# Cross-attention on eight cores: score banks by head parity, one accumulator bank, mixing two quarters at a time

### Which function is being tuned?

```python
mu = jnp.mean(input, axis=(1, 2), keepdims=True)
var = jnp.var(input, axis=(1, 2), keepdims=True)
xn = (input - mu) * jax.lax.rsqrt(var + EPS)            # input (n, 64, 256)
xn = xn * gamma[None, :, None] + beta[None, :, None]
q = jnp.einsum('oc,ncs->nos', Wq, xn) + bq[None, :, None]
kv = jnp.einsum('od,nds->nos', Wkv, context) + bkv[None, :, None]
...
att = jax.nn.softmax(jnp.einsum('nhqc,nhkc->nhqk', q * scale, k * scale), axis=-1)
y = jnp.einsum('nhqk,nhkc->nhqc', att, v)
y = y.transpose(0, 1, 3, 2).reshape(n, h * c, s)
out = jnp.einsum('co,nos->ncs', Wo, y) + bo[None, :, None]
return input + out
```

### What was edited?

The scores of one step take two of five banks in turn, so that step k's even heads and odd heads lie in banks 2k and 2k+1 modulo 5, and each bank is released by the exponentials of its own parity. One bank in all accumulates `mix`, which now works off two quarters at steps 4s+4 and 4s+6 and nothing at 4s+5 and 4s+7. A sample's values are projected and copied in one piece, in step 4s+1. VectorE adds output bias and input in one instruction for all samples but the last but one; the next sample's `mix` waits for it. In one step of five the row maxima take two instructions, where the two banks aren't neighbours. The set-up sums, one query item and some fillers move to other banks or steps.

```diff
-SCORE_SLOTS = 2
+SCORE_BANKS = 5
-STEP_FILLERS = {0: 3, 1: 3, 2: 3, 3: 1}
+STEP_FILLERS = {0: 3, 1: 3, 3: 1}
-VALUE_ITEMS = [(s, j) for s in range(B) for j in range(2)]
-VALUE_STEPS = ([1, 2] + [4 * s + 1 + 2 * j for s in range(1, B - 2) for j in range(2)]
-               + [4 * B - 7, 4 * B - 6, 4 * B - 5, 4 * B - 4])
+VALUE_STEPS = [1] + [4 * s + 1 for s in range(1, B - 1)] + [4 * B - 5]
...
+def score_bank(k, o):
+    return (2 * k + o) % SCORE_BANKS
...
-        score_banks = [pb(f"score_banks_{i}", [P, 2, BANK]) for i in range(SCORE_SLOTS)]
+        score_banks = pb("score_banks", [P, SCORE_BANKS, BANK])
-        acc_banks = pb("acc_banks", [P, 2, BANK])
-        acc = [acc_banks[:, i, :] for i in range(2)]
+        acc_bank = pb("acc_bank", [P, BANK])
+        acc = [acc_bank[:, :]] * (B - 1) + [score_banks[:, score_bank(STEPS - 3, 1), :]]
...
-                for i in range(KB // 4):
+                for i in range(KB // 2):
...
-                if k >= SCORE_SLOTS:
-                    pe.wait_ge(exp_ready, k - SCORE_SLOTS + 1)
+                if k >= 2:
+                    pe.wait_ge(exp_ready, 2 * (k - 2) + 1)
...
-                wait_value_copied(pe, 2 * s + (1 if parts[-1] > 0 else 0))
-                if parts[0] == 0 and steps.start == 0 and s >= 2:
-                    pe.wait_ge(y_biased_ready, s - 1)
+                wait_value_copied(pe, s)
+                if parts[0] == 0 and steps.start == 0 and s < B - 1:
+                    if s == 0:
+                        pe.wait_ge(out_bias_ready, 1)
+                    else:
+                        pe.wait_ge(y_ready, s)
...
-            project_queries(3)
...
-                    if s >= 0:
-                        mix(s, slice(0, BLOCKS), [part])
+                    if s >= 0 and part % 2 == 0:
+                        mix(s, slice(0, BLOCKS), [part, part + 1])
                 elif i == STEPS - 3:
-                    mix(B - 2, slice(0, BLOCKS), [1, 2])
-                elif i == STEPS - 2:
-                    mix(B - 2, slice(0, BLOCKS), [3])
+                    mix(B - 2, slice(0, BLOCKS), [2, 3])
...
-            def copy_values(n):
-                s, j = VALUE_ITEMS[n]
-                act.wait_ge(v_summed, n + 1)
-                act.copy(v[:, s, KB // 2 * j:KB // 2 * (j + 1), :, :].rearrange("r (i b) o c -> r b i (o c)", b=2),
-                         shared_banks[:, :, 0:2 * P].rearrange("r b (i x) -> r b i x", i=2)).then_inc(v_copied, 1)
+            def copy_values(s):
+                act.wait_ge(v_summed, s + 1)
+                act.copy(v[:, s, :, :, :].rearrange("r (i b) o c -> r b i (o c)", b=2),
+                         shared_banks[:, :, :].rearrange("r b (i x) -> r b i x", i=KB // 2)).then_inc(v_copied, 1)
...
-                if i >= 2 * BLOCKS and i % BLOCKS == 0:
-                    add_output_bias(i // BLOCKS - 2)
...
-                dve.tensor_reduce(neg_max[:, k, :],
-                                  score_banks[k % SCORE_SLOTS][:, :, :].rearrange("r o (t k) -> r (o t) k", t=2),
-                                  AX.X, ALU.max, negate=True).then_inc(max_ready, 1)
+                if score_bank(k, 0) < score_bank(k, 1):
+                    first = score_bank(k, 0)
+                    dve.tensor_reduce(neg_max[:, k, :],
+                                      score_banks[:, first:first + 2, :].rearrange("r o (t k) -> r (o t) k", t=2),
+                                      AX.X, ALU.max, negate=True).then_inc(max_ready, 1)
+                else:
+                    for o in range(2):
+                        ins = dve.tensor_reduce(neg_max[:, k, 2 * o:2 * o + 2],
+                                                score_banks[:, score_bank(k, o), :].rearrange("r (t k) -> r t k", t=2),
+                                                AX.X, ALU.max, negate=True)
+                    ins.then_inc(max_ready, 1)
...
-            def last_result():
-                s = B - 1
+            def result(s):
                 dve.wait_ge(mixed, s + 1)
-                dve.scalar_tensor_tensor(out=y[:, s, :], in0=acc[s % 2][:, 0:QH], scalar=out_bias[:, 0:1],
-                                         in1=x_res_sb[:, s, :], op0=ALU.add, op1=ALU.add).then_inc(last_y_ready, 1)
+                ins = dve.scalar_tensor_tensor(out=y[:, s, :], in0=acc[s][:, 0:QH], scalar=out_bias[:, 0:1],
+                                               in1=x_res_sb[:, s, :], op0=ALU.add, op1=ALU.add)
+                if s < B - 1:
+                    ins.then_inc(y_ready, 1)
+                else:
+                    ins.then_inc(last_y_ready, 1)
...
+                if i >= 2 * BLOCKS - 1 and i % BLOCKS == BLOCKS - 1:
+                    result(i // BLOCKS - 1)
                 if i + 2 < STEPS:
                     row_max(i + 2)
```

More of the change, by code:

```diff
@@ L65 @@
 FIRST_QUERY_ITEMS = 4
-VALUE_ITEMS = [(s, j) for s in range(B) for j in range(2)]
-VALUE_STEPS = ([1, 2] + [4 * s + 1 + 2 * j for s in range(1, B - 2) for j in range(2)]
-               + [4 * B - 7, 4 * B - 6, 4 * B - 5, 4 * B - 4])
+VALUE_STEPS = [1] + [4 * s + 1 for s in range(1, B - 1)] + [4 * B - 5]
 def query_item(i):
-    n = {3: 0}.get(i, (i - 2) // 2) + FIRST_QUERY_ITEMS
-    return n if (i == 3 or (i >= 4 and i % 2 == 0)) and n < len(QUERY_ITEMS) else None
+    n = {0: -1, 3: 0}.get(i, (i - 2) // 2) + FIRST_QUERY_ITEMS
+    return n if (i in (0, 3) or (i >= 4 and i % 2 == 0)) and n < len(QUERY_ITEMS) else None
 def value_items(i):
-    return [n for n, step in enumerate(VALUE_STEPS) if step == i]
+    return [s for s, step in enumerate(VALUE_STEPS) if step == i]
+def score_bank(k, o):
+    return (2 * k + o) % SCORE_BANKS
 SHARED_ORDER = [("query", 2)]
@@ L146, in build @@
         v = sb("v", [P, B, KB, 2, C])
-        y_biased = sb("y_biased", [P, 2, QH])
+        y_biased = sb("y_biased", [P, QH])
         y = sb("y", [P, B, QH])
-        score_banks = [pb(f"score_banks_{i}", [P, 2, BANK]) for i in range(SCORE_SLOTS)]
+        score_banks = pb("score_banks", [P, SCORE_BANKS, BANK])
         shared_banks = pb("shared_banks", [P, 2, BANK])
-        acc_banks = pb("acc_banks", [P, 2, BANK])
-        acc = [acc_banks[:, i, :] for i in range(2)]
+        acc_bank = pb("acc_bank", [P, BANK])
+        acc = [acc_bank[:, :]] * (B - 1) + [score_banks[:, score_bank(STEPS - 3, 1), :]]
         shared = [shared_banks[:, o, 0:K] for o in range(2)]
-        second_query_banks = [acc[o][:, 0:S] for o in range(2)]
         first_parts = [[shared_banks[:, o, 2 * QB * j:2 * QB * (j + 1)].rearrange("r (h q) -> r h q", h=2)
                         for o in range(2)] for j in range(2)]
-        other_parts = [[acc[o][:, 2 * (QH - QB) * j:2 * (QH - QB) * (j + 1)].rearrange("r (h q) -> r h q", h=2)
+        other_banks = [score_banks[:, score_bank(2, 0), :], acc_bank[:, :]]
+        other_parts = [[other_banks[o][:, 2 * (QH - QB) * j:2 * (QH - QB) * (j + 1)].rearrange("r (h q) -> r h q", h=2)
                         for o in range(2)] for j in range(2)]
-        qk_banks = [score_banks[0][:, o, :] for o in range(2)]
+        qk_banks = [score_banks[:, o, :] for o in range(2)]
+        d_banks = score_banks[:, 2:4, :]
         u_banks = [shared_banks[:, o, 0:HP * C] for o in range(2)]
         busy_bank = shared_banks[:, 0, :]
-        sums = acc[1]
+        sums = acc_bank
         mean_sums, var_sums, bias_sum = sums[:, 0:B], sums[:, B:2 * B], sums[:, 2 * B:2 * B + 1]
@@ L195, in build @@
         y_biased_ready, y_ready, last_y_ready = sem("y_biased_ready"), sem("y_ready"), sem("last_y_ready")
+        second_last_y_ready = sem("second_last_y_ready")
         first, rest = slice(0, PAIR), slice(PAIR, B)
@@ L207, in wait_first_queries_copied, with wait_value_copied @@
             eng.wait_ge(t_odd_copied, part + 1)
-        def wait_value_copied(eng, n):
-            eng.wait_ge(v_copied, n + 1)
+        def wait_value_copied(eng, s):
+            eng.wait_ge(v_copied, s + 1)
         def wait_shared_free(eng, item):
@@ L229, in store @@
             def store(s):
-                if s < B - 1:
+                if s < B - 2:
                     sync.wait_ge(y_ready, s + 1)
+                elif s == B - 2:
+                    sync.wait_ge(second_last_y_ready, 1)
                 else:
@@ L271, in key_biases @@
                         column = 2 * (hp % 2) + hp // 2
-                        pe.matmul(score_banks[1][r:r + C, o, column:column + 1], wk_sb[r:r + C, hp, :],
+                        pe.matmul(d_banks[r:r + C, o, column:column + 1], wk_sb[r:r + C, hp, :],
                                   vec[r:r + C, BQ + hp:BQ + hp + 1], start=True, stop=True)
@@ L281, in beta_biases @@
                         column = HP + hp // 2
-                        mm = pe.matmul(score_banks[1][r:r + C, hp % 2, column:column + 1], qk[q:q + C, hp // 2, o, :],
+                        mm = pe.matmul(d_banks[r:r + C, hp % 2, column:column + 1], qk[q:q + C, hp // 2, o, :],
```

(74 more changed lines are left out.)

4 lines of the change are left out of this document (2 added, 2 removed).

### Where does the old version spend its time?

One profiled execution on the slowest core, in us unless ns is written; L12 is line 12 of the kernel. 1 busy time (PEld: TensorE's weight loads), 2 busy tenths in 40 slices (PEclk: granted clock), 3 DMA queues, 4 the chain that ended last, 5 costly groups with the idle time before them and its releaser, 6 DMA issues.

```text
span 103.9 us, 3850 instructions; the slowest of 8 cores (103.2 to 103.9 us)
## 1 busy us (share of the span) xinstructions
PE 97.2 (94%) x1572; PEld 75.3 (72%) x1572; DVE 86.5 (83%) x139; ACT 86.0 (83%) x318; POOL 71.8 (69%) x54
## 2 busy tenths in 40 slices
PE   6999967998689999999999999999999999999990
PEld 6998745785477777777777777777777777778980
DVE  0226789895999999999999999999999999999951
ACT  0403599886599999999999999999999999997930
POOL 1015008579977799789978997899787678666810
PEclk9999999999999999999999999999999999999999
DMA  2989910000000000001000000010001000000010
GB/s 70 181 232 355 332 50 0 0 6 3 3 0 6 0 0 6 0 1 30 0 6 3 25 0 6 0 35 0 0 0 32 0 6 3 25 6 0 6 50 25
DMA packets 2753, 3.91 MB, mean 38 GB/s; under 512 B 432, under 2 KB 2224, under 8 KB 2736
## 3 DMA queue, kind: packets, MB, share of 16 engines
q1 hardware_dynamic: 2160, 3.15, 10.1%
q10 hardware_dynamic: 576, 0.53, 2.4%
HBM read 3.15 MB, written 0.52 MB: 35 GB/s over the span
## 4 chain that ended last, share of the span: by engine, by line
PE 78%; DVE 6%; POOL 6%; ACT 5%; issue 3%; POOLq 0%
PE score_banks L384 28%; PE acc_banks L401 27%; PE shared_banks L366 8%; PE shared_banks L254 7%; PE shared_banks L348 6%; ACT probs L467 4%; DVE neg_max L638 2%; POOL probs L771 2%; POOL probs L765 2%; POOL rstd L732 1%; DVE turned L666 1%; ACT t L498 1%; DVE xhat L605 1%; PE acc_banks L327 1%; PE shared_banks L293 1%
## 5 line engine op out<-in xcount | busy, mean ns | idle before, releaser
L765 POOL TENSOR_TENSOR probs<-probs,recip 128x1024 f32<-128x1024 f32 x30 | 56.7, 1893 | 17.2 <-DVE recip L644 17.2
L467 ACT ACTIVATE probs<-score_banks,neg_max 128x256 f32<-128x256 f32 x128 | 59.3, 490 | 0.7 <-DVE neg_max L638 0.6
L638 DVE TENSOR_REDUCE neg_max<-score_banks 128x4 f32<-128x1024 f32 x32 | 39.1, 1222 | 4.8 <-PE score_banks L384 4.0
L384 PE MATMUL score_banks<-ctx_sb,t 64*128 64x256 f32 x256 | 36.2, 401 | 1.5 <-ACT probs L467 1.4
L656 DVE STREAM_TRANSPOSE turned<-probs 128x1024 f32<-128x1024 f32 x30 | 36.6, 1219 | 1.1 <-POOL probs L765 1.1
L401 PE MATMUL acc_banks<-turned,v 128*64 128x128 f32 (+1 forms) x576 | 34.1, 266 | 0.2 <-DVE turned L666 0.2
L401 PEld LDWEIGHTS acc_banks<-turned,v 128*64 128x64 f32 x576 | 27.8, 137 | 7.1 <-issue 6.1
L467 ACT ACTIVATION_READ_ACCUMULATOR probs<-score_banks,neg_max 128x1 f32 x128 | 28.4, 222 | 0.0
L384 PEld LDWEIGHTS score_banks<-ctx_sb,t 64*128 64x128 f32 x256 | 22.4, 186 | 8.2 <-issue 5.0
L498 ACT ACTIVATE t<-shared_banks,d_col 128x256 f32<-128x256 f32 x26 | 11.1, 484 | 1.1 <-PE shared_banks L348 1.1
L520 ACT COPY v<-shared_banks 128x512 f32<-128x512 f32 x16 | 9.7, 609 | 2.2 <-PE shared_banks L366 2.0
(11 more groups left out here) (57 smaller groups left out, 39.1 us busy)
## 6 DMA issues: line engine op xcount, KB each, us to landing
ctx_sb<-ctx_rest SPq DMA_DIRECT2D x1, 896.0 KB, 9.2
x_sb<-x_rest SPq DMA_DIRECT2D x1, 768.0 KB, 7.3
out<-y SPq DMA_DIRECT2D x8, 64.0 KB, 1.6
x_res_sb<-x_res_rest SPq DMA_DIRECT2D x1, 384.0 KB, 4.5
wvo_sb<-wvo ACTq DMA_DIRECT2D x1, 256.0 KB, 5.5
wk_sb<-wk ACTq DMA_DIRECT2D x1, 128.0 KB, 3.0
x_res_sb<-x_res_first SPq DMA_DIRECT2D x1, 128.0 KB, 2.8
wq_sb<-wq ACTq DMA_DIRECT2D x1, 128.0 KB, 3.2
```

The source lines that it names most:

```text
L384: mm = pe.matmul(score_banks[k % SCORE_SLOTS][:, o, K * half:K * half + K], t[r:r + C, s, BLOCKS * half + j, :, :], ctx_sb[r:r + C, s, :], ...
L467: ins = act.activation(probs[:, k % PROB_SLOTS, o, half, :], score_banks[k % SCORE_SLOTS][:, o, K * half:K * half + K], ACT.Exp, bias=neg_ ...
L638: dve.tensor_reduce(neg_max[:, k, :], score_banks[k % SCORE_SLOTS][:, :, :].rearrange("r o (t k) -> r (o t) k", t=2), AX.X, ALU.max, negat ...
L765: pool.tensor_tensor(rows, rows, recip[:, k, :].unsqueeze(2).broadcast_to([P, 4, K]), ALU.mult).then_inc(probs_ready, 1)
```

### How long did it take before?

| what | value |
|---|---|
| time, median of 3 runs | 105.92 us (105.88 to 105.97) |
| the profiled execution: its time, the span of its slowest core | 105.69 us, 103.9 us |
| spans of the 8 cores | 103.2 to 103.9 us |
| granted TensorE clock | 0.998 to 1.0 |
| busy: PE, DVE, ACT, POOL | 97.2, 86.5, 86.0, 71.8 us |
| chain that ended last | PE 78%, DVE 6%, POOL 6%, ACT 5%, issue 3% |
| 48 to 56 us, busy of 8.00 us: PE, PEld, DVE, ACT, POOL | 8.00, 6.08, 7.48, 7.98, 7.12 us |

### Faster or slower?

Slower: a run takes 8.3% more time than it did.

The changed kernel takes 114.72 us (114.26 to 115.06) against 105.92 us: 1.083 times the time before, 95% interval 1.080 to 1.086. The profiled execution took 114.82 us with a span of 112.7 us, 8.8 us more than the 103.9 us before.

The account below looks back on a forecast made before the run. The prediction took TensorE to set the pace before (10.4 us per sample) and loops of waits through its reordered stages after; six samples losing 0.7 us each add 4.2 us, giving 110.1 us, range 105.7 to 112.0.

Parts of the forecast that it names:

- TensorE set the pace before: Middle of the kernel before: waits hold only TensorE's stages, 5.19 us per two steps, 10.4 us per sample of four steps.
- The order of the stages decides: Changed kernel, each sample: a mix of two quarters delays scores for VectorE, from 2.5 to 3.1 us after the turn.
- The longer of the two loops that were forecast: Middle samples: from those scores through whole values, copy, queries, two quarters, scores and VectorE's 2.5 us, about 11.3 us.
- as estimated (1.0): Longer loop: the copy of whole values takes 1.0 us, estimated from 0.62 us for half.
- Six samples at 0.7 us each: Some six samples each lose 0.5 to 0.9 us; likeliest sum 6 x 0.7 = 4.2 us.
- The shorter one: Middle samples: loop of two quarters, scores, three VectorE steps (7.5 us) and the result (0.35 us), 10.95 us per sample.
- The way to the other side: All samples: TensorE runs ahead, scores are always there, only VectorE's work counts; 104.9 us; chance of faster 0.19.
- The 10.25 us: VectorE's own work per sample in the changed kernel, on the way to the other side, 0.17 us less than before.

### Why the direction was right and the size too small

The prediction forecast 110.1 us, within 105.7 to 112.0, and slower; measured were 114.72 us, outside the range. Point by point:

- **TensorE set the pace before, at 10.4 us per sample.** Right: in the profile before, its stages follow one another without a break through the middle of the chain. ScalarE was as full, busy for 10.39 of the 10.41 us, which the prediction left out; in the changed kernel it was busy 9.9 us per sample, so this is not what set the new period.
- **The order of the stages decides, by a loop of waits.** Right, and the main cause. The longer of the two loops that were forecast runs from a sample's last turn through two quarters of the mix, scores, whole values, their copy, queries, two quarters, scores, and VectorE's maxima, reciprocal and turn, put at 11.3 us. The profile of the changed kernel shows exactly these stages, with 1.97, 1.06, 1.12, 1.02, 0.70, 1.90, 1.09, and 1.22 + 0.09 + 1.14 us, and with 0.2 us of signals between engines they make 11.5 us per sample against 10.4. With the values in halves again, and all else of the change kept, the period fell to 10.7 us and the time from 114.72 to 110.22 us. The kernel before, with its mix in pairs and nothing else changed, had a period of 10.7 us too and took 108.37 us in place of 105.95. The copy took 1.01 us, as estimated (1.0), but it was not what the loop paid for: TensorE worked off scores beside it. Of the 0.87 us that the halves saved in a sample, 0.52 were the second half of the values, and 0.35 the copy and the queries behind it.
- **Six samples at 0.7 us each, the middle of 0.5 and 0.9, 4.2 us in all.** This is the step that failed. The two numbers weren't a low and a high guess of one quantity but came from the periods of two loops, 10.95 and 11.3 us; where two loops hold at the same time the longer one sets the pace, and to take the middle has no meaning. The longer one was right within 0.2 us. The shorter one (two quarters, scores, three steps of VectorE, the result) was put too long: with the values in halves all its stages were still there, and the period was 10.71 us. Measured over six sample periods were 5.7 us in place of 4.2: 0.89 in the first with the clock held (11.46 against 10.57 us), 1.14 in each of the next four, and 0.25 in the last, whose chain doesn't run through the copy and the second pair. Even 0.9 us for each of the six would have made only 111.3 us; more than half of the 4.6 us that were missing lies in the next two points.
- **Nothing was put down for the head.** This failed too, by 2.1 us. The diff takes out the fillers of step 2 (matmuls whose product nobody uses), moves a query item and works off the values early, and TensorE stands still for 3.0 us in place of 1.4 while it waits for the third sample's normalisation. The granted clock then fell to half and stayed there into the first mix, which took 2.94 us in place of 1.97. With seven more fillers in the gap and nothing else changed, the stop was 1.43 us, the clock held and the kernel took 112.61 us. Which of the diff's moves opened the gap was not tried one by one. The Trainium skill states in "TensorE: Matmul & The Clock Gate", section "What's actually happening", that the throttled level is the default and that activity releases it; the trace agrees, with 0.50 from 26 to 32 us after the idle stretch and 1.00 once TensorE had been busy again.
- **Nothing was put down for the tail.** In the last steps the scores of the last step wait behind two quarters in place of one: 0.9 us by the two chains. The three terms, 1.5 us too little for the samples, 2.1 for the head and 0.9 for the tail, make 4.5 of the 4.6 us between 110.1 and 114.72 us.
- **The way to the other side**, TensorE running ahead with the scores always there and VectorE's own 10.25 us as the only limit, did not come about. VectorE waited 10.8 us in all for scores ahead of its maxima, against 4.0 us in the kernel before, and TensorE, whose next stage in the program's order was a mix, stood 1.2 us per sample waiting for a turn. The 10.25 us isn't the sum of the prediction's own terms either, 10.0 and 0.35 us; VectorE was busy 9.9 us per sample in the changed kernel.

Put back one after the other, three measured pieces make up the loss: 2.1 us by the clock, 4.4 us by whole values on top of that (112.61 to 108.17 us when the values came in halves again, with the gap filled in both), and 2.3 us that are left (108.17 against 105.92). The pairs alone cost the kernel before as much, 2.4 us; so all that the other parts of the change add to it, five banks, the single accumulator and the result on VectorE together, is within 0.2 us of nothing as long as the mix is paired. The 4.4 us are the price of whole values beside paired quarters; beside single quarters, with the result out of the way, they weren't tried.

That doesn't make the other parts free. When the pairs were taken back in the changed kernel, with nothing else changed, it took 116.07 us, since the result on VectorE then waited for the last quarter and held up the maxima. With halves, the filled gap, single quarters and the result moved behind the maxima it took 107.78 us, still 1.9 us more than before (interval of the ratio 1.009 to 1.023). Its chain has a period of 10.65 us that runs through the result on VectorE. From the first mix of sample 1 to that of sample 6 it took 53.45 us in place of 52.39, 1.1 us more, and the last instruction of its chain ended 1.3 us later than before; a further 0.65 us lies behind that instruction on the slowest core (2.7 us to the end of the span in place of 2.05), and its cause stays open. What five banks by parity would bring with two accumulators wasn't tried.

### What carries over to other kernels?

When several engines feed each other in order, write down each closed loop of waits, with the stages that must follow one another on each engine, and take the longest as the period; don't average them, and don't trust the sums of busy time per engine. In the changed kernel every engine's own sum was at most 10.2 us per sample, and the loop 11.5. To merge short stages into long ones took 0.2 us per sample off TensorE's own sum (10.41 to 10.23 us), but everything behind it in that engine's order comes later by the merged part, and a shared buffer is released later; look for who waits there. When an edit shortens such a loop, look where the work went: here half of the values fell into a stretch in which TensorE had only waited. Look also at the first and last samples on their own, where a filler that seems useless may be what holds the clock.

### What did the runs show of the hardware?

- An idle stretch of TensorE of 3.0 us at the start ended with the granted clock at 0.50 on all eight cores of the changed kernel; on the slowest one the work resumed at 26.8 us and the clock was back between 32 and 34 us. Idle stretches of 1.43 us in the same place, in the kernel before and in the kernel with the gap filled, left it at 1.00. With the values in halves the stretch was 2.73 us on all eight cores of one execution: six of them fell to 0.50, and two stayed at 1.00.
- The scores on the chain, wholly at a granted clock of 0.50, took 1.71 us in place of 1.06; the mix of 32 instructions, in which the clock came back, took 2.94 us in place of 1.97.
- ScalarE's copy out of PSUM took 1.01 us for 128 x 1024 and 0.61 us for 128 x 512, so one whole copy is 0.2 us cheaper than two halves, and yet the kernel with whole values was slower: there the queries waited for the copy, and the whole values stood on the loop.
